# A two-layer graph network kernel: nine gathered tiles a layer fetched by SyncE row by row, and twelve instead of eighteen tiles formed by selection

### What does this kernel compute?

```python
# N = 2500 nodes, D = 256, 82500 edges sorted by dst, R = 8 types
def L0(feat, norm, basis, coeff, bias, src, dst, etype):    # relational convolution
    h = feat
    for l in range(2):
        W = jnp.einsum('rb,bio->rio', coeff[l], basis[l])
        all_h = jnp.einsum('ni,rio->rno', h, W)
        msg = all_h[etype, src] * norm
        h = jax.ops.segment_sum(msg, dst, num_segments=2500) + bias[l]
        if l < 1:
            h = jax.nn.relu(h)
    return h

x = layernorm(x + L0(x, edge_weight1, ...))
x = layernorm(x + L1(x, ...))     # three mean aggregations over the same edges, with dense products
```

### What does the change do?

Nine tiles (75, 143, ..., 619) of each layer are fetched by SyncE, row by row, two slots in turn; their row numbers come in by one DMA and are scaled to byte addresses by VectorE once. SyncE reads 16 addresses at a time into registers. Twelve tiles of the first layer are formed by selection, 28 apart from tile 256, where there were eighteen, 19 apart. GpSimd leaves all of these out.

```diff
-SP_TILES = []
+SP_TILES = [75 + 68 * j for j in range(9)]
-HOT_TILES = [254 + 19 * j for j in range(18)]
+HOT_TILES = [256 + 28 * j for j in range(12)]
...
+        row_at = ei[0:len(SP_TILES) + len(ACT_TILES), 512:640]
...
         def dve_layer(e, l):
...
+                if l == 0 and t == 8:
+                    e.wait_ge(s_ix, 16)
+                    e.tensor_scalar(row_at, row_at, 4 * D, None, ALU.mult).then_inc(s_at, 1)
...
+        def sp_indices(e):
+
+            e.dma_start(row_at, src_rows[0:len(SP_TILES) + len(ACT_TILES), :]).then_inc(s_ix, 16)
...
         def sp_layer(e, l):
             if l == 0:
+                sp_indices(e)
                 sp_zero_rows(e)
```

### What does the profiler show before the change?

The page is one execution under the profiler, slowest core; times in us unless marked ns, Lnnn a source line. Parts: engine busy times, 40 slices in busy tenths (PEclk is TensorE's granted clock), DMA queues, the critical chain, the costliest instruction groups (busy, mean ns, idle before and its releaser), DMA issues.

```text
span 2253.0 us, 32300 instructions
## 1 busy us (share of the span) xinstructions
PE 1799.8 (80%) x10003; PEld 1493.8 (66%) x10003; DVE 1220.6 (54%) x4083; ACT 494.3 (22%) x1040; POOL 1279.1 (57%) x1307
## 2 busy tenths in 40 slices
PE   5677667878887887776788788888877777899997
PEld 3566556666766775565676667676766766777775
DVE  7767756666666666545566664443444445322344
ACT  2001112111111111112122223353212112343322
POOL 6766667666666676556666666666666666100011
PEclk9688989999998899887899889998998989999999
DMA  7333353333333333333333434444333334130011
GB/s 233 96 94 98 105 144 102 100 103 97 95 98 96 98 98 100 89 99 100 112 104 111 117 102 136 127 133 128 100 99 112 100 102 113 31 99 9 1 37 47
DMA packets 148682, 223.13 MB, mean 99 GB/s; under 512 B 79261, under 2 KB 104508, under 8 KB 148508
## 3 DMA queue, kind: packets, MB, share of 16 engines
q0 software_dynamic: 61152, 166.68, 26.1%
q1 hardware_dynamic: 51260, 40.65, 6.2%
q10 hardware_dynamic: 36096, 13.70, 2.3%
HBM read 203.66 MB, written 17.27 MB: 98 GB/s over the span
## 4 chain that ended last, share of the span: by engine, by line
PE 60%; DVE 12%; another core or an unknown queue 11%; issue 10%; ACT 4%; DVEq 1%; ACTq 1%; DMA 1%; POOL 0%; POOLq 0%
PE bank L1163 21%; PE bank L1005 12%; PE bank L1426 8%; PE bank L1055 3%; PE bank L988 3%; DVE RY L669 3%; PE bank L725 3%; DVE RY L661 2%; PE bank L1392 2%; PE bank L1436 1%; DVE RY L546 1%; DVE RY L547 1%; DVE hot L711 1%; ACT RY L817 1%
## 5 line engine op out<-in xcount | busy, mean ns | idle before, releaser
L1163 PE MATMUL bank<-RY 128*128 128x128 f32 x5088 | 751.0, 296 | 92.9 <-issue 78.9
L390 POOL DMA_INDIRECT RY<-in_x,si x627 | 641.9, 1024 | 306.8 <-issue 157.4
L1163 PEld LDWEIGHTS bank<-RY 128*128 128x128 f32 x5088 | 706.6, 211 | 143.6 <-issue 105.8
L390 POOL DMA_INDIRECT RY<-H,si x630 | 599.9, 952 | 340.4 <-issue 149.7
L669 DVE TENSOR_SCALAR RY<-iot,c,wgt 128x128 f32<-128x128 f32 x1290 | 445.7, 355 | 508.7 <-PE bank L1163 256.9
L1005 PE MATMUL bank<-RX,RY 128*128 128x256 f32 x704 | 199.0, 411 | 73.1 <-DVE RY L661 44.1
L834 ACT CAST RY<-bank 128x320 uint8<-128x320 f32 x215 | 91.2, 424 | 639.7 <-PE bank L988 335.4
L661 DVE TENSOR_TENSOR RY<-RY,bank 128x256 f32 x430 | 179.4, 417 | 73.0 <-remote 24.8
L1426 PE MATMUL bank<-Ar,hs 125*128 125x500 f32 x800 | 203.9, 405 | 0.0
L547 DVE TENSOR_SCALAR RY<-iotN,bcol 128x320 bf16<-128x320 f16 x645 | 203.6, 316 | 0.0
L988 PE MATMUL bank<-RY 128*128 128x320 bf16 x645 | 186.0, 319 | 19.1 <-DVE RY L547 12.5
(11 more groups left out here) (159 smaller groups left out, 1573.7 us busy)
## 6 DMA issues: line engine op xcount, KB each, us to landing
RY<-H,si POOLq DMA_INDIRECT x630
RY<-in_x,si POOLq DMA_INDIRECT x627
Ad<-RY ACTq DMA_DIRECT2D x215, 40.0 KB
A<-Ad SPq DMA_DIRECT2D x22, 312.5 KB
D<-Ad SPq DMA_DIRECT2D x14, 305.2 KB
RX<-in_basis ACTq DMA_DIRECT2D x2, 2048.0 KB
AhG<-Ad SPq DMA_DIRECT2D x6, 610.4 KB
H<-RY SPq DMA_DIRECT2D x23, 128.0 KB
```

Of the source, the lines that this page charges most:

```text
L390: e.indirect_dma_start(G[0:k, slot, :], None, table, bass.IndirectOffsetOnAxis(ap=index[0:k, t:t + 1], axis=0)).then_inc(s_land[slot], 16)
L1163: mm = e.matmul(bank[2 + wg % 3][:, c * 128:(c + 1) * 128], rows, S[0:k, n % NSS, :], start=(i == 0 and not ahead), stop=(i == TA - 1))
```

### What were the times without the change?

| | |
|---|---|
| time, median of 3 runs | 2258.37 us (2257.86 to 2259.46) |
| profiled execution | 2254.84 us, span 2253.0 us |
| mean granted TensorE clock | 0.902 |
| TensorE matmuls busy | 1799.8 us (80%) |
| VectorE busy | 1220.6 us (54%) |
| GpSimd busy | 1279.1 us (57%) |
| ScalarE busy | 494.3 us (22%) |
| gathers of layer one, layer two | 627 from x, 645 from H1 |
| first to last gather issue, layer one | 4.4 to 948.1 us |
| first to last gather issue, layer two | 965.1 to 1922.9 us |

### What happened to the run time?

Change in run time: +0.35%.

The changed kernel takes 2265.42 us (median of 25 runs, 2259.36 to 2273.0), the kernel before 2257.36 us (26 runs beside them). The ratio is 1.0035, with a 95% interval of 1.0025 to 1.0045: slower by about 8 us. The profiled execution took 2270.06 us with a span of 2268.2 us; it lies in the upper part of the runs, so its 15 us over the span of before overstate the loss.

A forecast was written before the change was run, and what follows sets the result against it. GpSimd's gather stream was taken as the main bound, TensorE second. Selections 11 us, first-layer gathers 4 and second-layer gathers 11 made 26 us, less 3 for returning waits: 2235 us, range 2217 to 2255.

The forecast's parts named there:

- The gathers that fall away: GpSimd's gathers at 1.25 us each: net 3 fewer in the first layer, 4 us; 9 fewer in the second, 11 us.
- returning waits: Second layer, TensorE not relieved: part of the 11 us returns as waits for slots; 3 us taken off in all.
- The selections: First layer: each VectorE comparison slows the gather beside it by 1.8 us; six selections fewer give back 11 us.
- The 52 us of TensorE's work: Six selections fewer spare TensorE six times 20 matmuls of 435 ns; shorter slot waits possible, but nothing counted.
- SyncE's rows: SyncE needs one row per 0.77 us, has little else to do and begins far ahead; no cost counted.
- The way to the other side: SyncE's late rows stall TensorE some 2 us at 18 tiles and slow gathers: 36 us, about 2268 us; slower 0.11.

### Why was the prediction wrong?

**The gathers that fall away: right, and rather too small.** It counted 1.25 us for each gather that GpSimd no longer does, 15 us for twelve net, since GpSimd sets the pace. With 18 gathers simply left out the kernel took 2228.4 us in place of 2257.2, 1.6 us each. GpSimd does set the pace to that degree. The 3 us that the prediction took off for returning waits were not needed.

**The selections: right in GpSimd's own time, not shown in the kernel's.** Six comparisons fewer were to give back 11 us, and six more gathers to take 7.5 of them. Twelve selections alone took 2257.0 us, 0.3 us below before, with an interval of 3.6 us faster to 1.1 slower; 3.5 us net is at its edge. GpSimd's gathers did take 11 us less than their number asks for, but its idle time rose by 6. The 52 us of TensorE's work were misread: 360 matmuls of the selection are busy 106.4 us together, since they overlap, so 120 are some 35 us; that the prediction counted nothing for them did no harm. The Trainium skill ("GPSIMD Engine Reference", section Specifications) says that GpSimd shares its SBUF interfaces with VectorE and is contended by VectorE instructions with two SBUF inputs. The trace agrees: the comparison reads two such inputs, and beside each of the eighteen 2.83 us comparisons of the kernel before one gather took 2.5 to 3.5 us in place of 0.94.

**SyncE's rows: priced at nothing; this is the step that failed.** The prediction said that SyncE "needs one row per 0.77 us, has little else to do, and begins a tile's rows far ahead". It asked only whether the rows would come in time. In the changed kernel's trace they did: SyncE had issued the last row of each of the 18 tiles 6 to 29 us before TensorE began with it. But the rows make the kernel slower where they are in time too. The main cause of the outcome is that SyncE brings each tile by 128 small DMAs: with nine tiles a layer brought so the kernel takes 2273.6 us (with eighteen selections), with the same bytes brought by one DMA a tile 2229.4 us. That is 44 us for 2304 DMAs, against a gain of 29 us from the gathers. 21.6 us of it stay when the rows have fixed addresses (2251.0 us). Reading the addresses into registers costs about 1 us (2230.4 us with all 144 readings and 288 DMAs). Together, 44 us lost against 29 gained, the rows alone make the kernel 16 us slower than before. With twelve selections beside them it is the measured 8 us; why the rows cost less there wasn't tested. Without that price the forecast would have been near: with one DMA a tile the kernel took 2229.4 us, and 2235 was predicted. How the small DMAs slow the other engines stays open, and so does whether the price goes with the DMAs themselves or with the instructions of SyncE that they bring.

**The way to the other side: right direction, wrong mechanism.** It named TensorE stalled some 2 us at each of the 18 tiles by late rows, 36 us, for 2268 us. The time came within 3 us of that, but by luck: in the changed kernel's trace no row was late. Where the rows were fetched with eighteen selections one tile was, and TensorE stood 3.5 us for it, a small part of the 44; with the rows in the first layer alone two were, for 8.2 us in the slowest of eleven executions. The other part of that sentence, rows that slow the gathers, is not it either in the plain sense: the median gather is 946 ns in both kernels. What grows is the idle time between them.

The Trainium skill ("DMA: Bandwidth & Descriptors", section Bandwidth) has the rule, beside a table of DMAs issued by GpSimd, that transfers under 64 KB are dominated by their descriptors. By that rule 1 KB a DMA is the wrong size, and the runs agree in direction; but the price in them is paid by the whole kernel and not by the transfer, at 9 to 19 ns a DMA.

**The waits invite another misreading.** Before the change TensorE found its gathered tiles long landed (by the transfers in the trace a median of 9 to 14 us before it began with them), and GpSimd waited 275 us in all beyond its usual 0.3 us between gathers. From that one would conclude that the gathers have slack and that GpSimd's pace decides nothing. The run without the 18 gathers, 29 us faster, refuted it. Slack between two engines in a ring of 16 slots says that one is ahead of the other, not that its work is free.

### What carries over to other kernels?

An idle engine is not a free one: price the requests it will issue, by number, and not only whether they arrive in time. Work taken from a busy engine should be replaced by few large DMAs where that can be done; 128 single-row DMAs cost this kernel 2.5 us a tile, more than the 1.6 us of the gather that they replaced. To see what a replacement costs, first run the kernel with the work simply left out: that ceiling (29 us faster) and the result with the substitute alone (16 us slower) give its price, 45 us, without any theory.

### What did the runs show of the hardware that was not expected?

The price of a small DMA on SyncE's queue is paid elsewhere. GpSimd's idle time before its gathers was 664 us in all with the 18 gathers left out and with one DMA a tile, 687 us with single rows at fixed places and 707 us with rows at addresses from memory, while SyncE's queue had the DMA engines for 6.5% in the three kernels that use it for tiles.

How it reaches the other engines is not settled. One clue is in both kernels: there are stretches in which instructions pass at 0.70 us each (on TensorE 0.11 us is usual), and nothing that the profile shows is waited for. In the kernel before, on TensorE:

```profile
413.03 0.61 PE L1163 MATMUL bank<-RY 128*128 128x128 f32 x4
413.95 0.35 PE L1163 MATMUL bank<-RY 128*128 128x128 f32 x1 [0.31 <-issue]
414.67 0.27 PE L1163 MATMUL bank<-RY 128*128 128x128 f32 x1 [0.37 <-issue]
415.37 0.36 PE L1163 MATMUL bank<-RY 128*128 128x128 f32 x1 [0.43 <-issue]
416.78 0.37 PE L1163 MATMUL bank<-RY 128*128 128x128 f32 x1 [1.05 <-issue]
```

and GpSimd, which had gone on at its own pace, then stands for the slot that TensorE frees late:

```profile
415.50 0.94 POOL L390 DMA_INDIRECT RY<-in_x,si  x1 [0.30 <-issue]
418.65 0.94 POOL L390 DMA_INDIRECT RY<-in_x,si  x1 [2.21 <-PE bank L1163]
```

In the changed kernel steps of 0.64 to 0.76 us from one instruction of SyncE to the next fill about 30% of the time between 40 and 1900 us; with rows at fixed places they fill 14%. One such stretch, on SyncE, TensorE and ScalarE together:

```profile
1463.74 0.59 PE L1014 MATMUL bank<-RY 128*128 128x256 f32 x2
...
1464.17 0.38 PE L1126 MATMUL bank<-RY 125*128 125x500 bf16 x1
...
1464.34 3.53 SPq L1273 DMA_DIRECT2D ei<-H  x6
...
1470.01 0.70 SPq L1327 DMA_DIRECT2D A<-Ad  x1
...
1470.83 0.37 ACT L896 COPY RY<-bank 128x256 f32<-128x256 f32 x1 [15.69 <-remote]
...
1471.77 0.60 PE L1126 MATMUL bank<-RY 125*128 125x500 bf16 x1 [7.22 <-ACT RY L884]
```

TensorE's matmuls stand still for 7.2 us behind a cast on ScalarE (L884). The cast stands behind ScalarE's copy L896, which takes the product of the matmuls L1014; these had ended at 1464.33 us, and the copy began only at 1470.83. In between SyncE's instructions passed at 0.70 us. That the two come together here is seen; that the row DMAs cause such stretches is not shown, since the kernel before has them too.
